# Attention's score and maximum products moved to opposite halves of the array's rows

## The edit

Even heads stay in the lower 64 rows and odd heads in the upper, but a group now holds four heads of one half: groups 0 and 1 the even heads, groups 2 and 3 the odd ones. As the scores are two groups behind the maxima, they read the other half of the rows. A score product reads 49 rows and a maximum product 48, with no zeros from the other head. `q_stack` has half the columns, and its zero rows and clearing go. The mask is added by two products of 64 rows for each bank: one over the whole diagonal block of every head in the bank, one over its last 64 columns. The heads' order in `v` and in the normalised output follows, the negated maxima of a group go to the stack in one transfer where there were four, and attention's loop over samples is written out.

```diff
@@ build_tables
-            nc.gpsimd.affine_select(out=tab.identb[:], in_=tab.identb[:], compare_op=ALU.not_equal, fill=1.0,
-                                    base=0, pattern=[[-1, P]], channel_multiplier=1).then_inc(ident_zeroed, 1)
-            nc.gpsimd.affine_select(out=tab.mask[:], in_=tab.mask[:], compare_op=ALU.is_ge, fill=-1e30,
-                                    base=0, pattern=[[-1, P]], channel_multiplier=1).then_inc(tables_done, 1)
+            nc.gpsimd.affine_select(out=tab.turn[:, HP:P], in_=tab.turn[:, HP:P], compare_op=ALU.not_equal, fill=1.0,
+                                    base=0, pattern=[[-1, HP]], channel_multiplier=1).then_inc(ident_zeroed, 1)
...
+            nc.gpsimd.affine_select(out=tab.mask[0:HP, 0:HP], in_=tab.mask[0:HP, 0:HP], compare_op=ALU.is_gt, fill=0.0,
+                                    base=0, pattern=[[1, HP]], channel_multiplier=-1).then_inc(half_masked, 1)
@@ attention_phase, schedule
-            for c in range(-1, 3):
-                for g in range(4):
-                    slot(At(0, c), g)
-            with eng.Fori(0, (B - 6) // 2) as k:
-                for c in (3, 4):
-                    for g in range(4):
-                        slot(At(k, c), g)
-            for c in range(B - 3, B + 1):
+            for c in range(-1, B + 1):
                 for g in range(4):
                     slot(At(0, c), g)
...
+        def half_of(g):
+
+            return g // 2, GH * (g % 2)
@@ sync
-                    for a in range(GH):
-                        row = q_stack[ps.par][64 * (a % 2) + 48:64 * (a % 2) + 49, GH * pg + a, :]
-                        sp.dma_start(row.rearrange("p (i n) -> p i n", i=NT), mneg[(g - 1) % 2][NT * a:NT * (a + 1), :]).then_inc(rows_set[(g - 1) % 2], 16)
+                    half, j = half_of(pg)
+                    rows = q_stack[ps.par][HP * half + TERMS_ROWS:HP * half + TERMS_ROWS + 1, j:j + GH, :]
+                    sp.dma_start(rows.rearrange("p a (i n) -> p (a i) n", i=NT), mneg[(g - 1) % 2][:]).then_inc(rows_set[(g - 1) % 2], 16)
@@ max_scores
                 for at, a in enumerate(heads):
-                    h = GH * g + a
-                    nc.tensor.matmul(bank[:, at * w:at * w + w], q_stack[s.par][:, h, i * P:(i + 1) * P],
-                                     k_stack[s.par][:, h // 2, 0:w], start=True, stop=False)
-                    ins = nc.tensor.matmul(bank[:, at * w + i * P:at * w + w], tab.identb[:], tab.mask[:], start=False, stop=True)
-                ins.then_inc(mx_done, 1)
+                    nc.tensor.matmul(bank[:, at * w:at * w + w], q_stack[s.par][rows, j + a, i * P:(i + 1) * P],
+                                     k_stack[s.par][rows, j + a, 0:w], start=(at == 0), stop=False)
+
+                last = bank[:, 0:nh * w].rearrange("p (a n) -> p a n", a=nh)[:, :, i * P:w]
+                over = tab.mask[const, :].rearrange("p (a n) -> p a n", a=1)
+                nc.tensor.matmul(last, tab.turn[const, HP:3 * HP], over.broadcast_to([HP, nh, P]), start=False, stop=False)
+                nc.tensor.matmul(last[:, :, HP:P], tab.turn[const, 0:P], over[:, :, 0:HP].broadcast_to([HP, nh, HP]),
+                                 start=False, stop=True).then_inc(mx_done, 1)
@@ scores
-                    ins = nc.tensor.matmul(bank[:, col:col + T - q0], k_stack[ss.par][:, hh // 2, kt * P:(kt + 1) * P],
-                                           q_stack[ss.par][:, hh, q0:T], start=True, stop=True)
+                    ins = nc.tensor.matmul(bank[:, col:col + T - q0], k_stack[ss.par][rows, j + ha, kt * P:(kt + 1) * P],
+                                           q_stack[ss.par][rows, j + ha, q0:T], start=True, stop=True)
```

More of the change, by code:

```diff
@@ L27 @@
 HALF = 0.5
+HP = P // 2
+TERMS_ROWS = 3 * DH
 class At:
@@ L122, in build_tables @@
         loaded = {n: sem(f"{n}_loaded") for n in ("w1", "w2", "b1", "qkv", "wo")}
-        ident_zeroed = sem("ident_zeroed")
+        ident_zeroed, half_masked = sem("ident_zeroed"), sem("half_masked")
         w1_hi, w2_hi, small_hi, tables_done = sem("w1_hi"), sem("w2_hi"), sem("small_hi"), sem("tables_done")
@@ L133, in _ @@
             sp.dma_start(tab.b1[:], b1T).then_inc(loaded["b1"], 16)
-            sp.wait_ge(loaded["b1"], 16)
+            sp.wait_ge(half_masked, 1)
+            sp.dma_start(tab.mask[HP:P, :], tab.mask[0:HP, :]).then_inc(loaded["b1"], 16)
+            sp.wait_ge(loaded["b1"], 32)
         @block.scalar
@@ L164, in _ @@
             nc.gpsimd.memset(tab.quarter[:], HALF / TOP_K).then_inc(tables_done, 1)
-            nc.gpsimd.memset(tab.identb[:], 0.0).then_inc(ident_zeroed, 1)
-            nc.gpsimd.memset(tab.mask[:], 0.0).then_inc(ident_zeroed, 1)
+            nc.gpsimd.memset(tab.turn[:], 0.0).then_inc(ident_zeroed, 1)
+            nc.gpsimd.memset(tab.mask[:], -1e30).then_inc(ident_zeroed, 1)
             pool.wait_ge(ident_zeroed, 3)
@@ L170, in _ @@
                                     base=0, pattern=[[-1, P]], channel_multiplier=1).then_inc(tables_done, 1)
-            nc.gpsimd.affine_select(out=tab.identb[:], in_=tab.identb[:], compare_op=ALU.not_equal, fill=1.0,
-                                    base=0, pattern=[[-1, P]], channel_multiplier=1).then_inc(ident_zeroed, 1)
-            nc.gpsimd.affine_select(out=tab.mask[:], in_=tab.mask[:], compare_op=ALU.is_ge, fill=-1e30,
-                                    base=0, pattern=[[-1, P]], channel_multiplier=1).then_inc(tables_done, 1)
+            nc.gpsimd.affine_select(out=tab.turn[:, HP:P], in_=tab.turn[:, HP:P], compare_op=ALU.not_equal, fill=1.0,
+                                    base=0, pattern=[[-1, HP]], channel_multiplier=1).then_inc(ident_zeroed, 1)
             pool.wait_ge(ident_zeroed, 4)
+            nc.gpsimd.affine_select(out=tab.turn[:, HP:P], in_=tab.turn[:, HP:P], compare_op=ALU.not_equal, fill=1.0,
+                                    base=-HP, pattern=[[-1, HP]], channel_multiplier=1).then_inc(tables_done, 1)
+            nc.gpsimd.affine_select(out=tab.mask[0:HP, 0:HP], in_=tab.mask[0:HP, 0:HP], compare_op=ALU.is_gt, fill=0.0,
+                                    base=0, pattern=[[1, HP]], channel_multiplier=-1).then_inc(half_masked, 1)
 def ffn_phase(nc, tag, tab, src, dst, Wr, br, b2):
@@ L509, in attention_phase @@
         cos_t, sin_t = sb("cos", [P, T], F32), sb("sin", [P, T], F32)
-        zeros = sb("zeros", [H // 2, T], F16)
         ones = sb("ones", [H // 2, T], F16)
@@ L523, in attention_phase @@
         qk = Split(sb("qk_hi", [P, 4, T], F16), sb("qk_lo", [P, 4, T], F16))
-        q_stack = [sb(f"q_stack{i}", [P, H, T], F16) for i in range(2)]
+        q_stack = [sb(f"q_stack{i}", [P, H // 2, T], F16) for i in range(2)]
         k_stack = [sb(f"k_stack{i}", [P, H // 2, T], F16) for i in range(2)]
@@ L541, in attention_phase @@
         image = nc.dram_tensor("qk_image", (4, D, T), F16, kind="Internal").ap()
-        tables_loaded, stacks_zeroed, stacks_set, consts_set = sem("tables_loaded"), sem("stacks_zeroed"), sem("stacks_set"), sem("consts_set")
+        tables_loaded, ones_made, stacks_set, consts_set = sem("tables_loaded"), sem("ones_made"), sem("stacks_set"), sem("consts_set")
         x_loaded, q_written, k_written, q_stacked = sem("x_loaded"), sem("q_written"), sem("k_written"), sem("q_stacked")
@@ L585, in of_group, with head_of @@
             return s + (g - lag) // 4, (g - lag) % 4
+        def half_of(g):
+            return g // 2, GH * (g % 2)
+        def head_of(g, a):
+            half, j = half_of(g)
+            return 2 * (j + a) + half
         @block.sync
@@ L590, in _, with read_stack @@
             sp.dma_start(sin_t[:], sin).then_inc(tables_loaded, 16)
-            def read_stack(stack, heads, part, rows):
+            def read_stack(stack, part, rows):
                 for par in range(2):
@@ L596, in read_stack @@
                         img = image[2 * part + lo].rearrange("(j a r) n -> a r j n", a=2, r=DH)[par]
-                        sp.dma_start(stack[64 * par + DH * at:64 * par + DH * at + DH, heads(par), :], img).then_inc(
+                        sp.dma_start(stack[HP * par + DH * at:HP * par + DH * at + DH, :, :], img).then_inc(
                             k_stacked if part else q_stacked, 16)
@@ L602, in slot @@
                 if isinstance(G, int) and G == FIRST_SLOT + 1:
-                    sp.wait_ge(stacks_zeroed, 6)
+                    sp.wait_ge(ones_made, 1)
                     for i in range(2):
                         for par in range(2):
-                            sp.dma_start(k_stack[i][64 * par + 48:64 * par + 49, :, :], ones[:]).then_inc(stacks_set, 16)
+                            sp.dma_start(k_stack[i][HP * par + TERMS_ROWS:HP * par + TERMS_ROWS + 1, :, :], ones[:]).then_inc(stacks_set, 16)
                     sp.wait_ge(stacks_set, 64)
@@ L640, in slot @@
                     hold(sp, issue, q_written, 32 * (n.b + 1))
-                    read_stack(q_stack[n.par], lambda par: slice(par, H, 2), 0, (0, 0, 1))
```

(43 more changed lines are left out.)

## The computation

```python
x = x + 0.5 * ffn(layernorm(x))
# attention, on layernorm(x), added to x:
q, k, v = split(x @ Wqkv.T)                    # 16 heads of 16
q = cos * q + rotate_half(q) * sin             # k likewise
scores = einsum('bhqd,bhkd->bhqk', q, k) / sqrt(16)
scores = where(causal, scores, -inf)
out = einsum('bhqk,bhkd->bhqd', softmax(scores), v)
x = x + out @ Wo.T
x = x + 0.5 * ffn(layernorm(x))
```

## Baseline

| what | value |
|---|---|
| median of 3 runs | 2465.36 us (2464.51 to 2467.04) |
| the profiled execution: its own time, its span | 2469.6 us, 2467.8 us |
| mean granted TensorE clock | 0.974 |
| TensorE (PE) busy | 2275.3 us, 92% |
| VectorE (DVE) busy | 1969.7 us, 80% |
| ScalarE (ACT) busy | 1365.5 us, 55% |
| GpSimd (POOL) busy | 1275.4 us, 52% |

### Its profile

How to read it: one execution, slowest core, us unless ns; L and a number is a source line. 1 busy time by engine, 2 the same in 40 slices (tenths; PEclk the granted TensorE clock), 3 DMA queues, 4 the chain that set the end, 5 groups by cost and what they waited for, 6 DMA issues and landing times. The chain is left out here.

```text
span 2467.8 us, 61020 instructions
## 1 busy us (share of the span) xinstructions
PE 2275.3 (92%) x18828; PEld 1422.1 (58%) x18828; DVE 1969.7 (80%) x4349; ACT 1365.5 (55%) x2567; POOL 1275.4 (52%) x1458
## 2 busy tenths in 40 slices
PE   2999999389999999999999999999999995999999
PEld 1666666146655555565555555655655552666666
DVE  4777776589889888898898898888988973777776
ACT  2455444046656666665566566656666663554454
POOL 2666665345445545554454455445544523666664
PEclk9999999589999999999999999999999997999999
DMA  4566665334543444344444444533443323566664
GB/s 159 167 210 202 196 195 181 78 61 95 97 88 87 88 88 87 88 92 84 88 87 92 83 88 92 98 82 81 95 94 88 79 53 103 188 198 195 206 207 163
DMA packets 281250, 296.35 MB, mean 120 GB/s; under 512 B 46096, under 2 KB 264048, under 8 KB 280944
## 3 DMA queue, kind: packets, MB, share of 16 engines
q1 hardware_dynamic: 280400, 291.34, 47.0%
q10 hardware_dynamic: 544, 1.05, 0.1%
HBM read 140.08 MB, written 83.89 MB: 91 GB/s over the span
## 5 line engine op out<-in xcount | busy, mean ns | idle before, releaser
L815 ACT ACTIVATE at_probs<-at_st_ps 128x512 f32<-128x512 f32 x1280 | 754.3, 603 | 553.6 <-PE at_st_ps L915 548.8
L745 DVE TENSOR_REDUCE at_mx<-at_mx_ps 128x1 f32<-128x512 f32 (+3 forms) x1408 | 842.4, 635 | 199.5 <-PE at_mx_ps L898 189.3
L667 POOL TENSOR_SCALAR_AFFINE_SELECT at_probs<-at_probs 128x512 f32<-128x512 f32 x512 | 318.7, 635 | 774.5 <-ACT at_probs L815 774.5
L896 PE MATMUL at_mx_ps<-at_k_stack,at_q_stack 128*128 128x512 f16 (+3 forms) x2048 | 539.8, 302 | 17.7 <-DMA at_k_stack<-qk_image 12.0
L915 PE MATMUL at_st_ps<-at_q_stack,at_k_stack 128*128 128x512 f16 (+3 forms) x2048 | 495.1, 303 | 43.1 <-issue 27.0
L898 PE MATMUL at_mx_ps<-mask,identb 128*128 128x128 bf16 x2048 | 387.0, 220 | 0.0
L420 ACT ACTIVATE f_h<-f_h_ps,f_b1s 128x512 f32<-128x512 f32 x256 | 175.9, 687 | 362.0 <-PE f_h_ps L462 351.0
L915 PEld LDWEIGHTS at_st_ps<-at_q_stack,at_k_stack 128*128 128x128 f16 x2048 | 167.6, 98 | 317.5 <-ACT at_probs L815 164.7
L932 PE MATMUL at_pv_ps<-at_probs,at_v 128*32 128x512 f32 (+3 forms) x4096 | 328.9, 439 | 1.2 <-POOL at_probs L667 0.6
L478 PE MATMUL f_y_ps<-f_w2hi,f_hhi 128*128 128x256 f16 x1024 | 279.3, 273 | 0.0
L478 PE MATMUL f_y_ps<-f_w2lo,f_hhi 128*128 128x256 f16 x1024 | 279.3, 273 | 0.0
(11 more groups left out here) (118 smaller groups left out, 3980.6 us busy)
## 6 DMA issues: line engine op xcount, KB each, us to landing
at_q_stack<-qk_image SPq DMA_DIRECT2D x192, 128.0 KB
at_k_stack<-qk_image SPq DMA_DIRECT2D x192, 128.0 KB, 4.4
f_x<-in_x SPq DMA_DIRECT2D x32, 512.0 KB, 5.7
f_w1hi<-w_hi SPq DMA_DIRECT2D x128, 128.0 KB, 2.5
f_w1lo<-w_lo SPq DMA_DIRECT2D x128, 128.0 KB, 2.2
f_b2s<-in_b SPq DMA_DIRECT2D x128, 128.0 KB, 3.8
f_w2hi<-w_hi SPq DMA_DIRECT2D x128, 128.0 KB, 4.2
f_w2lo<-w_lo SPq DMA_DIRECT2D x128, 128.0 KB, 4.2
```

The lines of the kernel that those rows point to most:

```text
L667: nc.gpsimd.affine_select(out=ap, in_=ap, compare_op=ALU.is_ge, fill=0.0, base=0, pattern=[[0, d] for d in dims] + [[1, P]], channel_multi ...
L745: nc.vector.tensor_reduce(o_ap, i_ap, AX_X, ALU.max).then_inc(max_done, 1)
L815: nc.scalar.activation(probs[:, c, :], st_ps[c % 2][:], ACT.Exp, scale=DH ** -0.5).then_inc(exp_done, 1)
L896: nc.tensor.matmul(bank[:, at * w:at * w + w], q_stack[s.par][:, h, i * P:(i + 1) * P], k_stack[s.par][:, h // 2, 0:w], start=True, stop=F ...
```

## Timing with the edit

Change in run time: -2.5%.

The changed kernel takes 2404.61 us (median of 4 runs, 2401.97 to 2406.72) where the kernel before took 2464.94 beside it: ratio 0.9754, 95% interval 0.9737 to 0.9771, 60 us less. The forecast was 2345 us, in a range from 2270 to 2425.

The account below looks back on a forecast made before the run. The prediction took TensorE to set attention's pace, with VectorE limiting the gain: 2465 us less 100 for products streaming together and 20 for the loop written out gave 2345 us, range 2270 to 2425.

Parts of the forecast that it names:

- TensorE sets the pace in attention, VectorE close behind.: Attention stage: over 600 us TensorE is busy 583.5 and VectorE 524.8, so TensorE sets the pace.
- The two products stream together in opposite halves.: Attention: score product and the maximum product issued behind it use different row halves and should stream together, leaving 8192 columns.
- A third off the 220 us for waits and weight loads, 150 us left on TensorE, 100 at the end.: Attention's products: full overlap saves 220 us, near 150 after a third off; VectorE's limit leaves some 100.
- the deduction: Third taken off 220 us for pairs separated by waits and weight loads no longer hidden behind 64-column products.
- Larger masks, with weight loads of their own.: Attention's mask products per group grow from 2048 to 3072 columns and 22 products, with weight loads of their own.
- The path to slower: Half-row products don't overlap or lower the clock; masks and weight loads cost 0.5 to 0.8 us a group: 2520 us; slower 0.13.
- VectorE rises to about 94% and caps the gain.: Attention: VectorE expected to rise from 87% to about 94% busy, holding the products' gain to some 100 us.
- The cap: VectorE's work stays, limiting the gain: 195 us at 100% busy, some 100 us at the expected 94%.
- The loop brings 20 us.: Attention's sample loop written out removes twelve TensorE waits, 27 us together, of which perhaps 20 us reach the end.

## Afterwards

### Why the kernel gained 60 us, and where the prediction missed

The main cause: letting score and maximum products stream in opposite halves of the array is worth 184 us (with both in the same half the changed kernel took 2588.8 us instead of 2404.6), but the half-row form costs nearly all of that elsewhere, 115 us in going to half rows, nearly all of it at the borders between half-row and full-row products, and 44 for larger masks, so that the products by themselves bring some 25 us (2429.4 us with full rows and only the loop written out, against 2404.6); the loop written out brings the other 37. The runs form one chain:

| step | time | difference |
|---|---|---|
| before | 2466.8 us | |
| loop written out | 2429.4 us | -37 |
| 22 mask products of 3072 columns for 16 of 2048, full rows | 2473.4 us | +44 |
| the products in half rows, all in the same half | 2588.8 us | +115 |
| opposite halves: the changed kernel | 2404.6 us | -184 |

(The kernel before took 2466.8 us beside these runs and 2464.9 beside the changed kernel, so the differences add up to 62 us and not 60. The order matters a little: a step is priced with TensorE as saturated as it is at that point. The third step takes the layout of q, the order of the heads and the single row transfer with it, and its 115 us hold some of a slow start of attention, where the granted clock was 0.69 from 480 to 600 us against 0.95 with full rows. Two readings of the traces from 600 to 1900 us, where the clock was 1.00 in both, are free of it. One goes by the time of a group of four heads, of which attention has 128, counted by VectorE's maximum reductions: 13.05 us against 12.20, 109 us in all. The other goes by the distances between the starts of products and gives 108 us.)

Point by point:

- *TensorE sets the pace in attention, VectorE close behind.* Held for the full-row kernels. They kept TensorE busy 583 to 597 of 600 us, and 1024 more mask columns a group cost 44 us, where 1024 x 0.42 ns x 128 is 55. In the changed kernel it is only partly so: taking 316 us of reductions from VectorE gave 25 us, and TensorE's array waits for the other engines as well (below).
- *The two products stream together in opposite halves.* Held: they start within 0.01 us of each other in the timeline, and over 1300 us two products stream at once for 2.05 us of a group's 11.65. By the Trainium skill, "TensorEngine Tiling (Array Packing)", Key Properties, different tiles can load weights and multiply in parallel, and this trace agrees.
- *A third off the 220 us for waits and weight loads, 150 us left on TensorE, 100 at the end.* This is the step that failed, by its size: the half-row products brought 25 us, not 100. The 220 us before the deduction were nearly right: by the starts (each product taken to stream for 0.42 ns a column), 2.05 us a group of overlap less 0.43 for the larger masks is 207 us. But the deduction of 70 us should have been some 170, by two terms:
  - The borders between half-row and full-row products. The deduction looked at pairs and at weight loads behind short products, and never at these. At a border about 0.09 us of the array stays empty: a half-row product follows a full-row one of 512 columns after 0.31 us instead of 0.22, a full-row one follows a mask product of 64 columns after 0.12 us instead of 0.03, and in the rows the next weights are not loaded during the product ahead. Attention interleaves projections and transposes with the score products so finely that a group has 9 such borders, 108 us in all by the starts. The section Key Properties of the Trainium skill's "TensorEngine Tiling (Array Packing)" states: "Changing tiling mode (not just tile) drains the TensorE". This trace agrees in that each change leaves the array empty, for 0.09 us.
  - Waits for banks. Gaps of over 0.03 us between products, borders and the product with V left out, rose from 0.36 us a group with full rows and the loop written out to 0.87, 65 us in all. Most stand at the score products, which wait for ScalarE's exponentials to free one of two score banks: a pair of products now takes 0.3 us of TensorE and an exponential 0.60, so where two pairs stand next to each other TensorE waits.
- *Larger masks, with weight loads of their own.* Their columns were counted; measured alone on full rows, 22 mask products of 3072 columns for 16 of 2048 cost 44 us. The path to slower counted eleven more weight loads a group, but 22 products for 16 are six more.
- *VectorE rises to about 94% and caps the gain.* It rose to 91%. The cap wasn't reached, as the losses on TensorE came first.
- *The loop brings 20 us.* It brought 37. The waits were read rightly (27 us in the trace), and it was wrong to take a quarter off: behind seven of the twelve turns the products ran at half clock for a while (0.40 us apart instead of 0.22), some 12 us by the granted clock, and that was left out of the sum.
- *The path to slower: no overlap, 0.5 to 0.8 us a group, about 2520 us.* Without overlap the kernel takes 2588.8 us, 1.2 us a group more than the full-row kernel with the loop written out; that path was under-priced, again by the borders. The granted clock was lower at attention's start (0.69 from 480 to 600 us without overlap, 0.90 with it) and 1.00 from 600 to 1900 us in both.

The two misses went opposite ways, 75 us too much for the products and 17 too little for the loop, and left the forecast of 2345 us some 60 us too low.

Still open is how much of the 108 us of borders the changed kernel really pays. Where the projections were gathered so that three borders a group fell away, it got 40 us slower, as much as a full-row kernel gathered in the same way (39 us): the 0.28 us a group that fewer borders give came back as further waiting. The 115 us were measured with TensorE saturated. And whether a drain or a later weight load is what the 0.09 us consist of, the rows can't tell apart.

### What to carry to other kernels

Before moving small products into parts of the array's rows, count the borders to full-row products in the instruction order and charge each way about 0.09 us; a part-row stretch pays when it is long, not when it is two products between projections. And read TensorE's load from the distances between starts: in the changed kernel its busy time held at 95% while 0.84 us of a group's 11.65 lay in borders and 0.87 in waits. When a change makes TensorE's share of a step shorter than another engine's (here 0.3 us for a pair of products against 0.60 for an exponential), look for where two such steps stand side by side. A loop's turn costs its wait and, where the granted clock falls, the slow stretch behind it.

### What the runs showed of the hardware that was not expected

- A border between full-row (128) and half-row (64) products costs 0.096 us inwards and 0.091 us outwards, whatever the products' length (311 ns for 216 behind 512 columns, 205 for 109 behind 256). From the product with V, which uses 32 columns of the array at a time, into half rows it costs no more than into full rows (525 ns from its last start to the next product in both kernels).
- In one half, a product of 64 columns starts 0.06 us after one of 128, and the next half-row product 0.03 us after it: the weight loads, 0.09 to 0.10 us each in the rows, stay hidden as long as no border is crossed.
- At a loop's turn TensorE idled for up to 2.6 us, and behind seven of twelve turns the granted clock was 0.76 over the next 7 us; with the loop written out the granted clock from 600 to 1900 us rose from 0.99 to 1.00.
- With both products in the same half the clock granted at attention's start, 480 to 600 us, was 0.69, although TensorE was busy 117.9 of the 120 us; in the changed kernel it was 0.90. TensorE had been busy only 4.3 of the 20 us before 480, and then the clock stayed at its lower level of 1.2 GHz (0.50) from 480 to 540 us with TensorE busy 18.4, 19.6 and 20.0 of each 20 us. No run here says why.
